# Cross-attention of a perceiver layer: the short remainder of the context goes first, and the last supersteps run by query tile

## The edit

- The step of 512 tokens is the first and forms superstep 0 alone; supersteps 1 to 12 take two steps of 1,024 each. The first transfers are half as large, and every step sits in the other half of the buffer than before.
- At the start TensorE makes the keys of superstep 2's first step ahead of the scores of superstep 1.
- Wo is loaded after step 6, not 5. The fold of its sum, with ACT's two copies, moves to superstep 10, ahead of that superstep's output turn; the residual products and their additions move to superstep 11.
- The products of supersteps 11 and 12 are made per query tile (`pv_rows`: 16 matmuls of 128 columns in place of two times 8 of 256). In superstep 12 maxima, fades, sum and projection go tile by tile; the running sum is projected by a product of its own, accumulated in PSUM, in place of a DVE addition. Twelve and eight keep-awake matmuls are put in between; eight of those behind it are gone and six become five.
- The denominators are summed over the four blocks of 32 partitions by a product with a constant `quads`, built on POOL at the start, in place of a chain of eight small DVE copies and additions.
- kK's two parts get a home of their own in the context buffer and are made in supersteps 11 and 12, ahead of their former place. qK's copies are interleaved with the layer norms, and the Sqrt table is loaded earlier.
- Key scores go k0, q0, k1, q1 in place of k0, k1, q0, q1, and the lists of ACT and DVE for them are reordered.

```diff
             for n in range(1, STEPS + 1):
-                b, width = n % 2, STEP if n < STEPS else 2 * HALF0
+                b, at = n % 2, SMALL + (n - 1) * STEP
                 if n >= 2:
                     sp.wait_ge(kp_done, n - 1)
-                if n == 5:
+                if n == 6:
                     sp.dma_start(wo_sb, Wo.rearrange("(g p) n -> p g n", p=P)).then_inc(wo_in, 16)
...
# POOL
-            for u in range(2, LAST + 1):
+            for u in range(2, LAST):
                 denominators(u, u % 2)
                 place_fade(u, u % 2)
                 if 3 <= u < 3 + len(wo_sums):
                     fold_wo(u - 3)
+            place_last_fade(0)
+            denominators(LAST, LAST % 2)
+            place_last_fade(1)
...
# TensorE
+            def pv_rows(u, par, st, dst):
+                pe.wait_ge(probs_turned, 4 * u + 2 * st + 2)
+                pe.wait_ge(v_done, 2 * u + 1)
+                if st == 0:
+                    pe.wait_ge(o_out, u)
+                nt = HALF // P
+                for part in range(2):
+                    for j in range(nt):
+                        for h in range(2):
+                            block = (2 * h + part) * nt + j
+                            last = pe.matmul(dst[DH * h:DH * (h + 1), :], v_rows[par][:, part, j * P + DH * h:j * P + DH * (h + 1)],
+                                             xprobsT[par][:, 4 * st:4 * st + 4, 32 * block:32 * (block + 1)],
+                                             start=(part == 0 and j == 0), stop=(part == 1 and j == nt - 1))
+                return last
...
-            kp(1, 1, HALF)
+            next_keys(1, 0)
             pe.wait_ge(ev("q_high"), 1)
-            scores(0, 0, 0)
-            turn_keys(0, 0, 1)
-            next_keys(1, 0)
-            scores(0, 0, 1)
+            scores(0, 0, 0, 1, HALF0)
             next_keys(1, 1)
+            scores(0, 0, 1, 1, HALF0)
             turn_keys(1, 1, 0)
             turn_keys(1, 1, 1)
-            superstep(1, 1)
-            for u in range(2, LAST - 1):
+            next_keys(2, 0)
+            scores(1, 1, 0)
+            next_keys(2, 1)
+            pv(0, 0, 0, 1, HALF0)
+            scores(1, 1, 1)
+            turn_keys(2, 0, 0)
+            turn_keys(2, 0, 1)
+            for u in range(2, LAST - 2):
                 superstep(u, u % 2)
+            scores(LAST - 2, 0, 0)
+            pe.wait_ge(ev("wo_summed"), len(wo_sums))
+            pe.matmul(kp_bank[0], fold[:], wo_sum, start=True, stop=True).then_inc(ev("wo_folded"), 1)
+            turn_o(LAST - 4)
+            pv(LAST - 3, 1, 0)
+            pe.wait_ge(ev("wo_dup_ready"), 2)
+            next_keys(LAST - 1, 0)
+            scores(LAST - 2, 0, 1)
+            next_keys(LAST - 1, 1)
+            pv(LAST - 3, 1, 1)
+            turn_keys(LAST - 1, 1, 0)
+            turn_keys(LAST - 1, 1, 1)
             scores(LAST - 1, 1, 0)
...
+                pe.matmul(kp_bank[st], q_full[0:DH + 1, st * P:(st + 1) * P], wo_ext, start=True,
+                          stop=True).then_inc(ev("xattn_ready"), 1)
+            turn_o(LAST - 3)
+            pv(LAST - 2, 0, 0)
+            pv(LAST - 2, 0, 1)
+            scores(LAST - 1, 1, 1)
+            pe.wait_ge(ev("q_added"), 1)
+            next_keys(LAST, 0)
+            turn_o(LAST - 2)
+            pe.wait_ge(ev("q_added"), 2)
+            next_keys(LAST, 1)
+            pv_rows(LAST - 1, 1, 0, of_bank[:, 0:P])
+            turn_keys(LAST, 0, 0)
+            turn_keys(LAST, 0, 1)
+            scores(LAST, 0, 0)
+            pv_rows(LAST - 1, 1, 1, of_bank[:, P:T]).then_inc(o_ready, 1)
+            turn_o(LAST - 1)
+            keep_awake(kp_bank[0], 12)
+            scores(LAST, 0, 1)
...
+            pv_rows(LAST, 0, 0, of_bank[:, 0:P]).then_inc(o_ready, 1)
+            turn_acc(0)
+            project(0, kp_bank[1])
+            keep_awake(kp_bank[0], 8)
+            pe.wait_ge(denom_done, LAST + 1)
+            pe.matmul(SB[1][:, 0:QB], quads[:], denom, start=True, stop=True).then_inc(ev("denom_summed"), 1)
+            pv_rows(LAST, 0, 1, kp_bank[0][:, 0:P]).then_inc(o_ready, 1)
+            turn_acc(1)
+            project(1, SB[3])
...
             scores_of("k", 0)
             turn_rows(hln, [T6, T7], "h", [1])
+            scores_of("q", 0)
             scores_of("k", 1)
-            scores_of("q", 0)
             turns_of("k", 0)
             scores_of("q", 1)
             turns_of("k", 1)
...
# ACT
+            act.wait_ge(ev("wo_folded"), 1)
+            act.activation(wo_dup, kp_bank[0], ACT.Copy).then_inc(ev("wo_dup_ready"), 1)
+            act.activation(wo_ext[0:DH, :], kp_bank[0][0:DH, :], ACT.Copy).then_inc(ev("wo_dup_ready"), 1)
+            superstep(LAST - 2, 0)
+            soft(LAST - 1, 1, 0)
+            o_copy(LAST - 2)
+            soft(LAST - 1, 1, 1, (0,))
+            keys_out(LAST, 0, 0)
+            soft(LAST - 1, 1, 1, (1,))
+            fade_out(LAST - 1)
+            attn_high("kK")
+            keys_out(LAST, 0, 1)
+            values_out(LAST, 0, 0)
+            values_out(LAST, 0, 1)
...
             soft_exp("k", 0, B[0])
+            attn_high("vK")
+            soft_exp("q", 0, B[2])
             soft_exp("k", 1, B[1])
-            attn_high("vK")
             probsT_out("k", 0)
-            soft_exp("q", 0, B[2])
             probsT_out("k", 1)
...
# DVE
             soft_max("k", 0, B[0])
+            soft_norm("k", 0)
+            attn_low("vK", 0, 1)
+            soft_max("q", 0, B[2])
+            attn_low("vK", 1, 2)
+            soft_norm("q", 0)
             soft_max("k", 1, B[1])
-            soft_norm("k", 0)
+            probsT_low("k", 0)
             soft_norm("k", 1)
-            attn_low("vK")
-            soft_max("q", 0, B[2])
-            probsT_low("k", 0)
             soft_max("q", 1, B[3])
-            soft_norm("q", 0)
+            probsT_low("k", 1)
             soft_norm("q", 1)
-            probsT_low("k", 1)
             attn_low("kV")
```

More of the change, by code:

```diff
@@ L398, in _ @@
                       allow_small_or_imprecise_dtypes=True).then_inc(consts_done, 1)
+            pool.memset(quads[:], 0.0).then_inc(consts_done, 1)
+            for n in range(7):
+                pool.wait_ge(consts_done, MADE["slot_id"] + 1 + n)
+                pool.affine_select(out=quads[:], in_=quads[:], compare_op=ALU.not_equal, fill=1.0, base=32 * (n - 3),
+                                   pattern=[[-1, P]], channel_multiplier=1).then_inc(consts_done, 1)
             def denominators(u, b, first=False):
@@ L1224, in _ @@
             hT_out("xT", SB)
-            keys_out(0, 0, 0)
+            act.wait_ge(kp_done, 1)
+            act.activation(k_full[0][:, 0, 0:HALF0], kp_bank[1][:, 0:HALF0], ACT.Copy).then_inc(k_full_done, 1)
             act.wait_ge(ev("q_ready"), 1)
@@ L1662, in _, with attn_low @@
             superstep(3, 1)
-            with dve.Fori(4, LAST, 2) as u:
+            def attn_low(unit, first=0, stop=2):
+                for g, home, raw in list(halves(unit))[first:stop]:
+                    dve.wait_ge(ev("attn_high"), g + 1)
+                    dve.tensor_tensor(home[:, 1, :], raw, home[:, 0, :].bitcast(F32),
+                                      ALU.subtract).then_inc(ev("attn_low"), 1)
+            with dve.Fori(4, LAST - 2, 2) as u:
                 superstep(u, 0)
@@ L1686, in _ @@
-            then(dve.tensor_copy(near[0:64, :], denom[64:128, :]))
-            then(dve.tensor_tensor(nearest[0:64, :], denom[0:64, :], near[0:64, :], ALU.add))
-            then(dve.tensor_copy(other[0:32, :], nearest[32:64, :]))
-            then(dve.tensor_tensor(near[0:32, :], nearest[0:32, :], other[0:32, :], ALU.add))
-            sums = near[0:32, :].rearrange("p (s i) -> p s i", s=ST)
-            for i in range(4):
-                then(dve.tensor_copy(spread[32 * i:32 * (i + 1), :], sums[:, :, i]))
```

292 lines of the change are left out of this document (160 added, 132 removed).

## The program it belongs to

```python
x = x + xattn(ctx, ctx, layernorm(x), wi, Wo, bo)    # x: 256 x 512, ctx: 25088 x 512
# xattn: qp, kp, vp = q @ wi, k @ wi, v @ wi          (wi: 512 x 64; k and v are both ctx)
#        attn = softmax(qp @ kp.T / 8)
#        head = qp + attn @ vp
#        tile(head, 16) @ Wo + bo                     (= head @ (sum of Wo's 16 blocks) + bo)
x = x + attn(layernorm(x), qK, qV, kK, kV, vK, vV, pK, pV, fK, fV)
# k = softmax(h @ kK.T / sqrt(512)) @ kV, q and v alike with their own pairs (512 x 512 each)
x = x + ffn(layernorm(x), w12, w3, gate_w)
```

## The kernel as it stood

| | us |
|---|---|
| median of 3 runs (lowest, highest) | 550.01 (548.99, 551.0) |
| the profiled execution, its time | 548.89 |
| its span in the trace | 547.2 |
| TensorE busy | 507.7 (93%) |
| VectorE busy | 419.8 (77%) |
| ScalarE busy | 328.7 (60%) |
| superstep 1 of the cross-attention starts | 34.64 |
| superstep 11 starts | 192.72 |
| first key scores behind it start | 231.21 |

### One profiled run, no edit

How to read it: one execution, slowest core, us unless ns; L and a number is a source line. 1 busy time by engine, 2 the same in 40 slices (tenths; PEclk the granted TensorE clock), 3 DMA queues, 4 the chain that set the end, 5 groups by cost and what they waited for, 6 DMA issues and landing times.

```text
span 547.2 us, 11166 instructions
## 1 busy us (share of the span) xinstructions
PE 507.7 (93%) x4243; PEld 346.1 (63%) x4243; DVE 419.8 (77%) x709; ACT 328.7 (60%) x640; POOL 34.5 (6%) x105
## 2 busy tenths in 40 slices
PE   5989999999999997689998889898799999999995
PEld 1334544454454454479866777687688888888885
DVE  2377778777877786968575876998888998998994
ACT  2445544554454445556474646876577788778772
POOL 2000001111110100000312000000000000000000
PEclk9999999999999997899999999999899999999999
DMA  8999888889987400516420402558777987986001
GB/s 332 335 359 397 318 325 322 324 320 334 380 337 261 174 1 2 198 37 237 146 78 1 153 2 105 211 211 333 293 239 283 383 313 255 372 311 225 0 2 41
DMA packets 35937, 122.45 MB, mean 224 GB/s; under 512 B 2609, under 2 KB 2609, under 8 KB 31282
## 3 DMA queue, kind: packets, MB, share of 16 engines
q1 hardware_dynamic: 35602, 121.27, 59.5%
q10 hardware_dynamic: 288, 0.52, 0.3%
HBM read 121.26 MB, written 0.52 MB: 223 GB/s over the span
## 4 chain that ended last, share of the span: by engine, by line
PE 45%; DVE 11%; ACT 4%; issue 2%; DVEq 0%; POOL 0%; ACTq 0%
PE score_banks L1084 15%; PE bank L1120 7%; PE score_banks L662 2%; PE score_banks L713 2%; DVE w_split L1874 2%; PE score_banks L862 2%; PE bank L1093 1%; PE bank L672 1%; PE score_banks L886 1%; PE score_banks L1009 1%; PE bank L862 1%; PE bank L662 1%; PE bank L536 1%; ACT w_split L1396 1%; ACT arena L1401 1%
## 5 line engine op out<-in xcount | busy, mean ns | idle before, releaser
L1166 ACT ACTIVATE xprobs<-score_banks,small 128x512 f32<-128x512 f32 (+1 forms) x104 | 67.9, 664 | 97.9 <-DVEq L1606 69.3
L1731 DVE TENSOR_TENSOR w_split<-arena,w_split 128x1024 fp32r<-128x1024 f32 x96 | 114.0, 1219 | 7.0 <-ACT w_split L1297 5.1
L1297 ACT ACTIVATE w_split<-arena 128x1024 fp32r<-128x1024 f32 x96 | 100.7, 1060 | 15.3 <-PE score_banks L1084 9.9
L490 PE MATMUL bank<-arena,wi_sb 128*64 128x512 f32 (+1 forms) x400 | 91.5, 598 | 6.4 <-DMA arena<-in_ctxT 6.4
L1084 PE MATMUL score_banks<-w_split,xg 128*128 128x512 f32 x384 | 88.8, 390 | 1.0 <-issue 1.0
L1615 DVE STREAM_TRANSPOSE xprobsT<-xprobs 128x1024 f32<-128x1024 f32 (+1 forms) x52 | 61.6, 1184 | 34.1 <-ACT xprobs L1166 32.7
L1084 PEld LDWEIGHTS score_banks<-w_split,xg 128*128 128x128 f32 x384 | 71.7, 188 | 16.9 <-ACT xg L1466 1.3
L1587 DVE TENSOR_REDUCE small<-score_banks 128x2 f32<-128x1024 f32 (+1 forms) x52 | 57.2, 1137 | 14.0 <-PE score_banks L521 14.0
L490 PEld LDWEIGHTS bank<-arena,wi_sb 128*64 128x64 f32 x400 | 26.6, 138 | 54.7 <-issue 53.2
L521 PE MATMUL score_banks<-k_full,hT 64*32 64x256 f32 (+1 forms) x1664 | 49.9, 371 | 5.1 <-ACT xprobs L1166 3.9
L536 PE MATMUL bank<-xprobsT,v_rows 128*64 128x256 f32 x392 | 48.5, 390 | 0.0
(11 more groups left out here) (315 smaller groups left out, 734.3 us busy)
## 6 DMA issues: line engine op xcount, KB each, us to landing
arena<-in_ctxT SPq DMA_DIRECT2D x23, 2048.0 KB, 8.8
arena<-in_w12T SPq DMA_DIRECT2D x32, 1024.0 KB, 5.1
arena<-in_w3T SPq DMA_DIRECT2D x16, 1024.0 KB, 5.6
arena<-in_fKT SPq DMA_DIRECT2D x4, 1024.0 KB, 7.3
arena<-in_fV SPq DMA_DIRECT2D x4, 1024.0 KB, 5.1
arena<-in_ctxT SPq DMA_DIRECT2D x4, 512.0 KB, 6.1
arena<-in_Wo SPq DMA_DIRECT2D x1, 2048.0 KB
arena<-in_kKT SPq DMA_DIRECT2D x1, 1024.0 KB, 11.0
```

Source lines behind the costliest of these rows:

```text
L490: last = pe.matmul(kp_bank[b][DH * h:DH * (h + 1), 0:half], wi_sb[:, k, :], ctx_buf[:, b, k, h * half:(h + 1) * half], start=(k == 0), sto ...
L1166: act.activation(xprobs[:, qb, 0:2 * width].rearrange("p (h n) -> p h n", h=2), score_banks[:, 2 * p:2 * p + 2, 256 * q:256 * q + width], ...
L1297: act.activation(w_split[:, i % 4, 0, :], raw, ACT.Copy).then_inc(part_high, 1)
L1731: return dve.tensor_tensor(w_split[:, i % 4, 1, :], raw, w_split[:, i % 4, 0, :].bitcast(F32), ALU.subtract)
```

## Expected

TensorE alone bounds the cross-attention, the softmax loop nearly as long. Key scores +0.5, v0 +1.4 and clock +1.1 make +3.0 us: 551.9 profiled, 553.0 median; likeliest case 551 to 556, with the others 547.8 to 557.0.

## Timing with the edit

Slower: a run takes 0.61% more time than it did.

The changed kernel takes 553.67 us (median of 9 runs, 551.29 to 556.28), the kernel before 549.9 in the same session: a ratio of 1.0061 with an interval of 1.0035 to 1.0086, so it is slower by 0.6%. The forecast was 553.0. The profiled execution ties for the fastest of the nine: 551.29 us, span 549.6; against the 547.2 before it is 2.4 us longer.

The account below looks back on a forecast made before the run.

Parts of the forecast that it names:

- Start: Up to superstep 3: it starts at 58.1 against 66.15 us, with a 4.4 us idle gap and 1.25 clock loss.
- the landings: Transfers in the start: step 1 lands at 12.7 us, step 2 at 17.8, step 3 taken as 23.3.
- The stated range (up to +1.7): Unknown cost of step 3's landing in the start: -0.4 to +1.7 us.
- Middle: Supersteps 3 to 10: 126.6 us as before, plus 0.9 for the fold and 1.5 waiting on POOL's last sum.
- Tail: Superstep 11's start to the first key scores: 43.4 us before clock loss, against 38.5 in the kernel before.
- The clock loss of 1.2: Tail: last product and projection partly at half speed, between 0 and 2.3 us, taken as 1.2.
- the clock holds: Rival: no lower clock in the two later gaps; 550.7 us, no change; chance 0.20.
- Key and query scores: v0 starts 15.45 us after the first key scores (+1.4), with a 3.0 wait on norm k1; clock adds 1.1.
- The loads of the product by tile: Rival: weight loads bind this product at 3.7 us, +1.6 at each of two exposed ones; 556.2 us; chance 0.10.
- the list: Skill page's rule: the product by query tile carries every load openly, 3.4 us, total up some 2.6; traces disagreed.
- The start has no gap: Rival: probabilities of superstep 1 come 4.4 us earlier; 5.6 less, 547.4 us, faster; chance 0.08.
- the new order pays: Rival: DVE has norm k1 ready at 12.1, not 15.1; removes 3.0 and 1.1; 548.9 us, no change; chance 0.12.

Follow-up runs that it names:

- e4: Changed kernel with twenty-two keep-awake matmuls ahead of the scores of superstep 2; 553.13 us, ratio 1.0053 to the kernel before.
- e10: Changed kernel with step 2's transfer in two, one half issued at once; 551.98 us, ratio 1.0030 to the kernel before.
- control: The changed kernel itself run once more, with no edit; 553.45 us, ratio 1.0066 to the kernel before.
- e1: Changed kernel with the scores of superstep 1, tile 0, ahead of the keys of step 3; 550.31 us, ratio 1.0003 to the kernel before.
- e2: Changed kernel with POOL's seven sums of Wo begun one superstep earlier; 552.94 us, ratio 1.0043 to the kernel before.
- e6: Changed kernel without the twelve and the eight keep-awake matmuls in superstep 12; 554.84 us, ratio 1.0097 to the kernel before.
- e3: Changed kernel with maxima and norms of k0 and q0 ahead of the vK splits, ACT likewise; 552.81 us, ratio 1.0045 to the kernel before.
- the four: Changed kernel with start scores first, sums early, norms first and superstep 12's scores first together; 545.73 us, ratio 0.9926 to the kernel before.
- e7: Changed kernel with the former key and query score order and lists on TensorE, ACT and DVE; 553.20 us, ratio 1.0045 to the kernel before.

## Afterwards

### Why the prediction was right, point by point

The sum was right (553.0 forecast, 553.67 and 553.45 measured; for the profiled execution 551.9 forecast, 551.29 measured), but by luck in part: against the forecast the profile has +2.9 us at the start, -0.85 in the middle, -1.3 in the tail, -1.55 in the key and query scores and +0.24 behind them, together -0.6. And the median stood 2.4 above the profiled execution, where I had taken 1.1.

- **Start.** Forecast 58.1, measured 60.98. The mechanism was right: an idle gap ahead of the scores of superstep 2 (4.4 forecast, 3.85 measured, 3.47 to 4.24 in the other profiles with it) with half clock behind it (loss 1.25 forecast, 1.4 by e4). The failed step is that of the landings. I let step 1's keys start when its transfer landed (12.7), but TensorE's own first work runs to 13.77. I let step 2's transfer follow step 1's at once (17.8), though SP issues it only after the keys of step 0; that leaves the hole that e10 closes, and the keys start at 19.51. The keys of step 3, taken as 23.3, start at 25.66, released by ACT's copy of the turned values of superstep 1, which stands behind the late step 2 (in the control at 25.82 by step 3's landing itself). The stated range (up to +1.7) didn't hold the +2.4. From superstep 2's scores to superstep 3 it is 17.4 forecast and 17.67 measured.
- **Middle.** Forecast 129.0, measured 128.15. The wait of TensorE on POOL's last sum is there, 0.87 in place of 1.5: the sum ended 2.78 us behind the start of superstep 10, in the kernel before 3.34. In e1 and e4, where superstep 2 runs at full clock, it ends 3.35 and 3.34 behind, as in the kernel before, and the wait is 1.45 and 1.44: the 1.5 was right for that case. e2 shows that POOL's queue is the whole cause of the wait.
- **Tail.** Forecast 43.4 without clock loss, measured 43.30. The product by tile takes 1.85 (the distance of two starts), where I took 2.1 between 1.83 and 2.3. The clock loss of 1.2 was a mean: it is none or about 1.5, five times in eight. So the rival "the clock holds" is true of the profile shown and of the control's, the forecast of most others.
- **Key and query scores.** v0 forecast at 15.45 + 1.1 of clock, measured 15.00 and no loss in the profile. The new wait is the one named, TensorE on the normalisation of k1 (3.0 forecast, 2.46 measured). In e1, e6 and e10 the clock did fall behind it, and v0 took 4.6 us in place of 3.0.
- **Rivals.** The loads of the product by tile don't bind (1.85, the rival said 3.7). The Trainium skill, "TensorE: Matmul & The Clock Gate", section "The mechanism", says in its list that a load overlaps running matmuls only when its row group differs; these loads use all rows and the traces don't agree. The same section also lets a load go ahead that targets the background weight buffer, and with that the traces agree (1.85 and 1.83 us with twice the loads); the prediction weighed only the list. "The start has no gap" and "the new order pays" are both false of the change. e1 and e3 go part of the way: e1 leaves idle times of 1.67 and 1.49 us in place of the gap and is level with the kernel before, not faster, and e3 has v0 0.3 earlier than before.

Where did the expected gain of the change go? Superstep 3 does start 5.2 us earlier, but the 7.9 us of work that moved behind superstep 11 are in that. By the experiments the change pays about 3 us for the start's order, 0.9 for the wait on POOL, 1.3 for the lists of k and q, and one to three clock stretches of some 1.4 us each; with these removed it is worth 4.3 to 5.8 us. The tail is 4.4 to 4.8 us longer than before with those 7.9 us more in it. How much of this is the bare loop of superstep 12, and how much the products by tile save, is not shown; no run here put the old tail behind the new start.

### What to carry to other kernels

When a stage is bound by one engine, moving work around it changes only its ends: count there which landing, copy or list is late next, with the issue condition of every transfer and not only its bandwidth. Small repairs are best judged by distances inside the trace, and together: three single ones of 0.4 to 1.3 us disappeared here in the spread of the medians, the start's order alone showed with 3.2, and the four gave 7.4 us by the ratios. Look too for what one repair does to the next wait (e1 lengthened the one on POOL), and at the part of the trace that the edit doesn't touch: it moved by 2.15 us between two profiles. An idle gap of 1.5 to 3.5 us was paid at the lower clock in some executions only, so look at several before trusting the one profile.

### What the runs showed that I had not expected

- Thirty-two products of 128 columns with a load of 64 columns each take 1.85 us from start to start, sixteen of 256 columns 1.83: twice the loads cost nothing that can be seen.
- The same idle time of about 1.5 us was followed by half clock in five of eight profiles. The wait of 2.46 us ahead of turned k1 stands in nine profiles, and the clock fell behind it in three (e1, e6, e10). One low stretch lasted from 225.5 to 228.9 (e1), another from 42.9 to 49.7 (e10). Nor does a longer gap settle it: TensorE stood 3.48 us ahead of the keys of step 2 in e2 and the clock stayed at 1.00, while behind 2.06 us in e1 and 2.55 in e7, at the same place, it fell to 0.50. The row of e2:

```profile
21.30 3.65 PE L526 MATMUL bank<-arena,wi_sb 128*64 128x512 f32 x16 [3.48 <-DMA arena<-in_ctxT]
```

- The landing of one and the same transfer varied between executions: the keys of step 2, with the same list on SP, started between 19.08 (control) and 21.30 (e2).
